# Attention operands stacked for one product per head, reciprocals of the sums taken once per head, and a new order of the work

**Trace summary.** The page is one execution under the profiler, slowest core; times in us unless marked ns, Lnnn a source line. Parts: engine busy times, 40 slices in busy tenths (PEclk is TensorE's granted clock), DMA queues, the critical chain, the costliest instruction groups (busy, mean ns, idle before and its releaser), DMA issues.

```text
span 1603.3 us, 37460 instructions
## 1 busy us (share of the span) xinstructions
PE 1438.6 (90%) x12200; PEld 1036.9 (65%) x12200; DVE 1377.4 (86%) x2682; ACT 1157.5 (72%) x2168; POOL 1026.4 (64%) x1210
## 2 busy tenths in 40 slices
PE   4889999999999999999999999999838888899998
PEld 3667776776777677767776677677623444566665
DVE  4888888888888888888888888888849999788887
ACT  5777777777777777777777777777635665677876
POOL 6677777767676767676767776777538884233332
PEclk9999999999999999999999999999969999999999
DMA  4011110111001101110110111110023331155445
GB/s 126 29 34 34 40 41 32 32 42 39 32 32 42 39 32 32 48 32 32 32 48 32 32 37 44 32 32 24 21 72 119 105 105 66 53 158 156 144 145 158
DMA packets 99014, 95.68 MB, mean 60 GB/s; under 512 B 6816, under 2 KB 98720, under 8 KB 98976
## 3 DMA queue, kind: packets, MB, share of 16 engines
q1 hardware_dynamic: 98976, 95.19, 18.6%
HBM read 61.61 MB, written 33.55 MB: 59 GB/s over the span
## 4 chain that ended last, share of the span: by engine, by line
PE 48%; ACT 19%; issue 16%; DVE 14%; POOL 1%; DMA 1%; ACTq 0%; SPq 0%; POOLq 0%; DVEq 0%
ACT kT_hi L530 9%; PE psum L792 8%; PE psum L750 8%; PE psum L869 8%; ACT q_ops L538 7%; PE psum L898 6%; PE psum L778 6%; PE psum L779 5%; DVE acc_max L1132 4%; DVE kT_lo L962 3%; DVE m_neg L989 3%; ACT xn L569 2%; PE psum L668 2%; PE psum L670 2%; PE psum L669 2%
## 5 line engine op out<-in xcount | busy, mean ns | idle before, releaser
L551 ACT ACTIVATE probs<-psum 120x512 f32<-120x512 f32 x512 | 297.6, 595 | 190.6 <-PE psum L779 168.4
L396 POOL TENSOR_TENSOR kh_hi<-kT_hi,half_mask 128x480 fp32r<-128x480 f32 x256 | 244.9, 989 | 189.5 <-ACT kT_hi L530 189.5
L989 DVE TENSOR_REDUCE m_neg<-psum 128x4 f32<-128x480 f32 x512 | 321.3, 648 | 14.0 <-PE psum L750 3.5
L750 PE MATMUL psum<-kh_hi,q_ops 128*128 128x480 f32 x512 | 223.1, 437 | 85.2 <-DVE v_pair L971 76.6
L869 PE MATMUL psum<-xqT,w1q 128*128 (+1 forms) x1024 | 256.9, 385 | 26.5 <-DVE acc_max L1132 19.1
L778 PE MATMUL psum<-q_ops,kh_hi 128*120 128x256 f32 x1024 | 270.9, 290 | 1.6 <-DVE x_max L1018 1.4
L779 PE MATMUL psum<-q_ops,kh_lo 128*120 128x256 f32 x1024 | 261.8, 281 | 0.0
L404 POOL TENSOR_TENSOR kh_lo<-kT_lo,half_mask 64x480 fp32r<-64x480 f32 x256 | 246.7, 983 | 0.0
L1003 DVE RECIPROCAL r_den<-psum 128x256 f32<-128x256 f32 x128 | 223.9, 1750 | 1.0 <-PE psum L792 1.0
L750 PEld LDWEIGHTS psum<-kh_hi,q_ops 128*128 128x128 f32 x512 | 97.0, 189 | 189.1 <-POOL kh_hi L396 92.7
L656 ACT ACTIVATE h_i<-psum,hid_bias,hid_scale 128x512 int16<-128x512 f32 x256 | 178.3, 780 | 55.0 <-PE psum L869 45.4
(11 more groups left out here) (162 smaller groups left out, 3297.6 us busy)
## 6 DMA issues: line engine op xcount, KB each, us to landing
x_t<-x_dram SPq DMA_DIRECT2D x64, 512.0 KB, 4.1
x_t<-in_x SPq DMA_DIRECT2D x64, 256.0 KB, 2.8
x_dram<-xres SPq DMA_DIRECT2D x64, 256.0 KB, 2.1
out<-y_t SPq DMA_DIRECT2D x32, 512.0 KB, 3.2
ctx_t<-in_ctx SPq DMA_DIRECT2D x64, 120.0 KB, 2.5
w_raw<-in_L_ffn_w SPq DMA_DIRECT2D x2, 1024.0 KB, 10.2
w_raw<-in_L_xattn_Wk SPq DMA_DIRECT2D x1, 256.0 KB, 3.8
w_raw<-in_L_xattn_Wv SPq DMA_DIRECT2D x1, 256.0 KB, 4.1
```

Source lines behind the costliest of these rows:

```text
L396: last = pool.tensor_tensor(kh_hi[:, par, c, h], kT_hi[:, c, h].bitcast(F32).unsqueeze(1).to_broadcast([P, HH, KEYS]), half_mask[:].unsque ...
L551: act.activation(probs[0:KEYS, c, hl:hl + 2], bank[B_ST[p % 2]][0:KEYS].rearrange("k (e s) -> k e s", e=2), ACT.Exp, scale=SCALE).then_inc ...
L750: pe.matmul(bank[B_S[u % 2]][:, 0:HH * KEYS], q_ops[:, par, c, h, 0, t * P:(t + 1) * P], kh_hi[:, par, c, h].rearrange("p h k -> p (h k)") ...
L989: dve.tensor_reduce(m_neg[:, par, t, h:h + 4], bank[B_S[u % 2]][:, 0:HH * KEYS].rearrange("p (h k) -> p h k", h=HH), AX.X, ALU.max, negate ...
```

**Old kernel.**

| what | value |
|---|---|
| time, median of 3 runs | 1605.42 us (1604.42 to 1606.11) |
| the profiled execution's own time, its span | 1605.06 us, 1603.3 us |
| busy over the span: PE, DVE, ACT, POOL | 90%, 86%, 72%, 64% |
| of this in a stretch of phase A, 600 to 860 us: PE, DVE, ACT, POOL | 241.95, 229.29, 197.00, 186.55 us |
| DMA, mean over the span | 60 GB/s |
| DMA share, GB/s from 600 to 860 us | 0.11, 37 GB/s |
| mean granted clock of PE | 0.988 of full speed |

**Task.**

```python
x = x + tanh(g_xattn[0]) * attention(layernorm(x), ctx)   # x: 64 batches x 256 tokens x 256, ctx: 64 x 120 keys x 256
x = x + tanh(g_ffn[0]) * quantised_ffn(layernorm(x))      # hidden 1024, integer activations and weights

def attention(Q, K):            # 16 heads of 16
    q, k, v = heads(Q @ Wq + bq), heads(K @ Wk + bk), heads(K @ Wv + bv)
    P = softmax(q @ k.T / 4)    # 256 x 120 for each head
    return merge(P @ v) @ Wo + bo
```

**Modification.** Queries and keys are projected to their natural layout (128 features on the partitions), written to DRAM with high and low parts, and read back so that each pair of heads has a stack of three blocks of 32 partitions (q high, q low, q high against k high, k high, k low), with 16 rows for the maxima below. The keys of the two heads of a pair stand on alternate rows with zeros between, and one product over 96 partitions, or 112 with the maxima, gives a head's scores. Keys are projected for two batches at once, and the context arrives transposed by the host, which also reorders the heads' columns of Wq, Wk and Wo. Each head's values have a column of ones beside each column, so that one product gives output and sum on alternate partitions. ACT copies them from PSUM, DMAs gather the sums to 64 x 64, DVE takes their reciprocals, DMAs spread these, and GpSimd multiplies. The maxima's rows go to their eight places by a DMA. PE begins a step with two units of scores for the maxima and then projects the next batch; DVE takes the first maximum ahead of the low part of the queries. Phase A has two more steps ahead and two more behind.

```diff
+    r_dram = nc.dram_tensor("r_dram", [2, 4, 2, CH * SEQ], F32).ap()
+    q_dram = nc.dram_tensor("q_dram", [2, 2, CH, P, SEQ], F32).ap()
+    k_dram = nc.dram_tensor("k_dram", [2, 2, CH, P, 2 * KEYS], F32).ap()
...
-        q_ops = sa("q_ops", [P, 2, CH, 2, 2, SEQ], F32R)
-        kT_hi = sa("kT_hi", [P, CH, 2, KEYS], F32R)
-        kT_lo = sa("kT_lo", [HALF, CH, 2, KEYS], F32R)
...
-        kh_hi = sa("kh_hi", [P, 2, CH, 2, HH, KEYS], F32R)
-        kh_lo = sa("kh_lo", [P, 2, CH, 2, HH, KEYS], F32R)
-        v_pair = sa("v_pair", [P, RING, HEADS, 2 * DK])
+        q_nat = sa("q_nat", [P, 2, CH, SEQ], F32R)
+        k_nat = sa("k_nat", [P, 2, CH, 2 * KEYS], F32R)
+
+
+        q_stack = sa("q_stack", [STACK + HEADS, RING, PAIRS, SEQ], F32R)
+        k_stack = sa("k_stack", [STACK + HEADS, 2, PAIRS, 2, 2, KEYS], F32R)
-        r_den = sa("r_den", [P, CH, SEQ])
+        od = sa("od", [P, 2, 2, CH, SEQ])
+        den_c = sa("den_c", [HALF, 2, HALF])
+        rden_c = sa("rden_c", [HALF, 2, HALF])
...
+            def maxima_stacked(b, r, par):
+                sp.wait_ge(m_ready, b + 1)
+                sp.dma_start(q_stack[STACK:STACK + HEADS, r].bitcast(F32),
+                             m_row[:, par].bitcast(F32).unsqueeze(1).to_broadcast([HEADS, PAIRS, SEQ])).then_inc(m_landed[par], 16)
+
+            def queries_saved(b, par):
+                sp.wait_ge(q_lo, b + 1)
+                sp.dma_start(q_dram[par].rearrange("l c p s -> p l c s"), q_nat[:].bitcast(F32)).then_inc(q_saved[par], 16)
+
+            def queries_stacked(r, par, nth):
+                sp.wait_ge(q_saved[par], 16 * nth + 16)
+                for block, part in enumerate((0, 1, 0)):
+                    sp.dma_start(q_stack[block * ROWS:(block + 1) * ROWS, r].bitcast(F32),
+                                 q_dram[par, part].rearrange("c (j x) s -> x (c j) s", x=ROWS)).then_inc(q_landed[par], 16)
+
+            def keys_saved(pair, par):
+                sp.wait_ge(k_lo, pair + 1)
+                sp.dma_start(k_dram[par].rearrange("l c p k -> p (l c) k"),
+                             k_nat[:].bitcast(F32).rearrange("p l c k -> p (l c) k")).then_inc(k_saved, 16)
+
+            def keys_stacked(pair, par):
+                sp.wait_ge(k_saved, 16 * pair + 16)
+                for block, part in enumerate((0, 0, 1)):
+                    rows = k_dram[par, part].rearrange("c (j x e) k -> e x (c j) k", e=2, j=4)
+                    for e in range(2):
+                        sp.dma_start(k_stack[block * ROWS + e:(block + 1) * ROWS:2, par, :, e].rearrange("x j b k -> x j (b k)").bitcast(F32),
+                                     rows[e]).then_inc(k_landed[par], 16)
+
+            def denominators(b, par):
+                sp.wait_ge(od_first, b + 1)
+                sp.wait_ge(od_second, b + 1)
+                sp.dma_start(den_c[:, par, :],
+                             od[1:P:ROWS, par].rearrange("j g c (q t) -> j (g c q) t", t=HALF)).then_inc(den_landed[par], 16)
+
+            def reciprocals_saved(b, par):
+                sp.wait_ge(rden_b, b + 1)
+                sp.dma_start(r_dram[par].rearrange("j g (q t) -> (j g q) t", t=HALF), rden_c[:, par, :]).then_inc(r_saved[par], 16)
+
+            def odd_heads_moved(par, nth):
+                sp.wait_ge(den_landed[par], 16 * nth + 16)
+                sp.dma_start(od[1:P:2, par, 0], od[0:P:2, par, 1]).then_inc(o_moved[par], 16)
+
+            def reciprocals_spread(b, par, nth):
+                if later(b, 2):
+                    sp.wait_ge(norm_done, b - 1)
+                sp.wait_ge(r_saved[par], 16 * nth + 16)
+                for g in range(2):
+                    sp.dma_start(r_rows[g:P:2, par].rearrange("p c s -> p (c s)"),
+                                 r_dram[par, :, g].unsqueeze(1).to_broadcast([4, DK, CH * SEQ])).then_inc(r_landed[par], 16)
+
+            def step(i, r, turn):
+                par, other = r % 2, 1 - r % 2
+                if exists(i, -1):
+                    maxima_stacked(i - 1, slot(r, -1), other)
+                if exists(i, -4):
+                    store(i - 4, r)
+                if exists(i, 1) and r % 2 == 1:
+                    keys_saved(halved(r, turn, 1), ((r + 1) // 2) % 2)
+                if exists(i, -1) and exists(i, 3):
+                    sp.wait_ge(xres_ready, i)
+                    load_x(i + 3, slot(r, 3))
+                if exists(i, 1):
+                    queries_saved(i + 1, other)
+                if exists(i, 1) and r % 2 == 1:
+                    keys_stacked(halved(r, turn, 1), ((r + 1) // 2) % 2)
+                if exists(i, 1):
+                    queries_stacked(slot(r, 1), other, halved(r, turn, 1))
+                if r % 2 == 0 and exists(i, 4):
+                    sp.wait_ge(ct_lo, halved(r, turn, 2) + 1)
+                    load_ctx(i + 4)
+                if exists(i, -2):
+                    denominators(i - 2, par)
+                if exists(i, -2):
+                    reciprocals_saved(i - 2, par)
+                    odd_heads_moved(par, halved(r, turn, -2))
+                    reciprocals_spread(i - 2, par, halved(r, turn, -2))
...
+            def normalised_output(b, par, nth):
+                pool.wait_ge(o_moved[par], 16 * nth + 16)
+                pool.wait_ge(r_landed[par], 32 * nth + 32)
+                if later(b, 1):
+                    pool.wait_ge(o_lo_b, b)
+                pool.tensor_tensor(o_f[:], od[:, par, 0], r_rows[:, par], ALU.mult).then_inc(norm_done, 1)
+
+            def o_low(b):
+                pool.wait_ge(o_hi_b, b + 1)
+                pool.tensor_tensor(o_lo[:], o_f[:], o_hi[:].bitcast(F32), ALU.subtract).then_inc(o_lo_b, 1)
...
+            def heads_kept(b, par, c, done):
+                act.wait_ge(pv_done_h, b * 2 + (c + 1))
+                if later(b, 2):
+                    act.wait_ge(norm_done, b - 1)
+                act.activation(od[:, par, :, c], bank[B_O[c]].rearrange("p (g s) -> p g s", g=2), ACT.Copy).then_inc(done, 1)
...
+            def max_rows(b, par, nth):
+                act.wait_ge(mt_done, b + 1)
+                if later(b, 2):
+                    act.wait_ge(m_landed[par], 16 * nth)
+                act.activation(m_row[:, par], bank[B_MT][0:HEADS, 0:SEQ], ACT.Copy).then_inc(m_ready, 1)
...
+                        heads_kept(i - 2, par, 1, od_second)
+                    if p == 3 and exists(i, -3):
+                        o_high(i - 3)
+                    if p == 5 and exists(i, -1):
+                        heads_kept(i - 1, other, 0, od_first)
+                    if p == 6 and exists(i, 2):
+                        inputs_high(i + 2)
+                    if p == 6 and exists(i, 2) and r % 2 == 0:
+                        keys_high(halved(r, turn, 2))
...
-            def score_unit(n, par, u):
-
-                t, c, h = u // 4, (u // 2) % 2, u % 2
+
+            def score_unit(b, r, par, nth, pair, slot_k, u):
+
+                t, half_u = u // 4, u % 4
                 if u == 0:
-                    pe.wait_ge(q_lo, n + 1)
-                if u == 1:
-                    pe.wait_ge(v_ready, n + 1)
-                if t == 0:
-                    pe.wait_ge(kh_hi_q, n * 4 + (u + 1))
-                if u >= 2:
-                    pe.wait_ge(max_done_u, n * UNITS + (u - 1))
-                pe.matmul(bank[B_S[u % 2]][:, 0:HH * KEYS], q_ops[:, par, c, h, 0, t * P:(t + 1) * P],
-                          kh_hi[:, par, c, h].rearrange("p h k -> p (h k)"),
-                          start=True, stop=True).then_inc(s_done_u, 1)
-
-            def maxima_transposed(n, par, ct):
-                pe.wait_ge(max_done_u, n * UNITS + UNITS)
-                pe.wait_ge(ct_lo, ct)
+                    pe.wait_ge(q_landed[par], 48 * nth + 48)
+                    pe.wait_ge(k_landed[slot_k], 96 * pair + 96)
+                if u >= 2 or later(b, 1):
+                    pe.wait_ge(max_done_u, b * UNITS + (u - 1))
+                for e in range(2):
+                    j = 2 * half_u + e
+                    last = pe.matmul(bank[B_S[u % 2]][:, e * 2 * KEYS:(e + 1) * 2 * KEYS].rearrange("p (e k) -> p e k", e=2),
+                                     q_stack[0:STACK, r, j, t * P:(t + 1) * P],
+                                     k_stack[0:STACK, slot_k, j, :, r % 2], start=True, stop=True)
+                last.then_inc(s_done_u, 1)
+
+            def maxima_transposed(b, par):
...
+                    pe.wait_ge(m_landed[par], 16 * nth + 16)
+                    if later(b, 3):
                         pe.wait_ge(x2_done, b - 2)
-                if p >= 2 or exists(b, -1):
+                if p >= 2 or later(b, 1):
                     pe.wait_ge(exp_done_p, b * PAIRS + (p - 1))
-                c = p // 4
                 for e in range(2):
-                    h, j = (p % 4) // 2, 2 * (p % 2) + e
-                    dst = bank[B_ST[p % 2]][0:KEYS, e * SEQ:(e + 1) * SEQ]
```

(157 more changed lines are left out.)

507 lines of the change are left out of this document (187 added, 320 removed).

**Forecast.** It took phase A's step to be bound by a new loop through the queries, 13.7 us plus up to 3.7 for keys every second step, so 14.2 us: 224 us saved, about 15 given back, forecast 1396 us, range 1330 to 1510.

**Outcome.** The edit cost 22.1% of the run time.

| | before | after |
|---|---|---|
| time, median | 1604.92 us | 1959.49 us (1955.52 to 1961.65, 4 runs) |
| the profiled execution's span | 1603.3 us | 1953.7 us |
| busy over the span: PE, DVE, ACT, POOL | 90%, 86%, 72%, 64% | 65%, 51%, 43%, 33% |
| DMA share and GB/s, 600 to 860 us | 0.11, 37 | 0.52, 136 |

The ratio is 1.2207, 95% interval 1.2181 to 1.2233. The first fence shows busy time by stretch of the changed kernel: us, then busy us (instructions) of PE, PEld, DVE, ACT and POOL, the granted clock, the DMA share and GB/s.

The account below looks back on a forecast made before the run.

Parts of the forecast that it names:

- The work removed: Phase A steps: one product pass, half the second scores' products, GpSimd's masking and two reciprocals go; 11 us DVE/PE left.
- The one reciprocal: DVE, each step: one 64 x 64 reciprocal replaces two of 1.75 us and should take a quarter of one, 0.44 us.
- The bytes and the landing times: Transfers each step: about 3 MB; landing grows 1.3 us per 256 KB; queries' save about 4.1 us, read back about 5.4.
- 14.2 us a step: Expected phase A step after the change, 3.5 us less than before; times 64 steps, 224 us saved.
- the 3.7 us for the keys: Every second step, 0.74 MB of keys stand in front of the queries' read back, adding up to 3.7 us.
- a faster queue under load: DMA queue expected to run faster under load, making the save, read back and keys' delay less; no size given.
- the slope I had reckoned with: Landing time against size: from 256 to 512 KB it grows from 2.8 to 4.1 us, thus 1.3 us for 256 KB.
- 1137: Phase A before the change: about 1137 of the 1605 us, as 64 steps of 17.7 us.
- The new loop is through the queries ... together 13.7 us: Phase A step: units and projection 1.9 us, split 2.3, save about 4.1, read back about 5.4, together 13.7 us.
- the other side's way: Slower case: one-queue transfers into 16 or 32 partitions run half-rate or block each other; 18.5 us a step, 1670 us; slower 0.12.
- Bytes or clock as the cause: Follow-up theories 2 and 3: bytes on the queue, or TensorE's clock, bound the step; no chance given.
- Head and tail: Two more steps at either end of phase A, with transfers exposed, give back about 15 us.

**Why the prediction was wrong.**

The prediction was 1396 us, faster; the kernel took 1959.49, 355 us more than before.

**Main cause.** All transfers of the new scheme are issued by SyncE in one program, each behind the waits of those ahead of it, and DVE waits for the smallest of them, the 16 KB of gathered sums, in the middle of its maxima. That gather was issued behind the read back of the next batch's keys and queries, although its input had been there 6 us earlier, and DVE idled 9.6 us a step for it. Moving this one transfer up took the kernel from 1959.49 to 1778.03 us; taking only DVE's wait out of the maxima, with every transfer where it was, took it to 1846.28. Sending the rows of the maxima ahead of the spreading of the reciprocals brought 1691.40, and moving the store's wait from in front of the saves 1625.87. The three moves on SyncE, of the gather, the maxima's rows and the store, with the same bytes and the same instructions, took back 334 of the 355 us. A step, 22.9 us in the changed kernel, then took 17.7 us, no less than before the change.

**The work removed: right but for TensorE.** I estimated 11 us a step of DVE, 7 of GpSimd, 10 of ACT and 11 of PE. In 260 us the trace shows 109.88, 77.01, 94.28 and 156.42, which at 23.2 us a step is 9.8, 6.9, 8.4 and 14.0. PE's was too low by 3 us, about 1 us of them from its lower clock (with extra products that raised the granted clock from 0.78 to 0.96 it was 13.1, when an estimated 4.2 us of extra products are taken off). The one reciprocal I put at 0.44 us took 0.545. None of it set the time, since no engine was busy for more than two thirds of a step.

**The bytes and the landing times: near in their terms.** I counted about 3 MB a step; 136 GB/s over 23.2 us is 3.2 MB. I put the save of the queries at 4.1 us, and it takes 4.1; I put their read back at 5.4 us, and with the maxima's rows on ACT's queue, where this loop is the bound, it took 5.95 from the first issue to the landing. I then took 14.2 us a step, although 13.7 and half of the 3.7 us for the keys are 15.6, because a faster queue under load would make the terms less. That was not borne out: the saves reached up to 420 GB/s, but the read backs ran at some 200, the slope I had reckoned with, and landed no sooner. (64 steps of 17.7 us are 1133 us, not 1137; nothing hangs on it.)

**"The new loop is through the queries ... together 13.7 us": the step that failed.** It named one loop, from the landing of the queries through scores, projection, split, save and read back to the next landing, and summed it as if SyncE were free. A second loop, through the gathered sums, was longer: 22.9 us a step. A third, through the reciprocals and the maxima's rows, stood behind that: 18.6 us in an even and 21.9 in an odd step once the gather was moved. I had the pieces, the order of SyncE's program and DVE's reciprocals between two maxima, and did not follow them round; I let them appear only as the other side's way, as transfers that hold each other up. That sentence named the mechanism, but with 18.5 us a step and a chance of 0.12 where it was 22.9.

**The loop through the queries itself was mis-sized.** Where it was the bound, with the gather moved up and the maxima's rows on ACT's queue, one even step took 17.9 us against my 13.7: units and projection 4.0 instead of 1.9, since PE came out of its idle stretch at 1.2 GHz with products 0.21 us apart; split 1.5 instead of 2.3; 2.4 us that I had not counted, between the split and the save, for the statistics, the store and the load that SyncE had ahead of it; save 4.1 as estimated; read back 5.95 instead of 5.4. The odd step ahead of it took 19.8 us, where my sum allowed up to 17.4. So in this order of SyncE's program the loop I had named was by itself no shorter than the 17.7 us of the kernel before, and the kernel with the gather moved up and the rows on ACT's queue took 1700.59 us.

**Bytes or clock as the cause: no.** With the bytes unchanged, order alone moved the time by 334 us. Extra products that raised the granted clock from 0.78 to 0.96 gained 41 us.

**Head and tail: mis-sized.** I gave 15 us to the steps added at either end. From the first transposition of the maxima to the last, 63 steps, the kernel with all three moves took 1112.3 us and the kernel before 1116.8; ahead of the first it took 14.0 us more, and behind the last, up to the feed-forward part, 12.3 more. So the steps are level, and what is left of the loss is the longer head and tail. In the changed kernel itself these are 13.5 and 12.5 us, 26 of the 355.

**What to carry to other kernels.**

When a change replaces engine work by transfers, write down every loop from a transfer's landing round to its next issue, and include in it the issuing engine's program: each wait in it delays all transfers behind it, and a small transfer lands with the large ones ahead of it. Issue first what is ready first and what the next engine waits for in the middle of its work, and place a wait for a transfer at the end of an engine's block of independent work, not within it. Measure each such move in the kernel that it is meant for: the store, put between the gather and the read backs, cost 37 us, and put behind the read backs in a later kernel gained 66 us (whether the place or the kernel made the difference is open).

**What the runs showed of the hardware.**

- An issue of a transfer of 16 to 512 KB held SyncE's sequencer for 0.4 to 0.7 us in most cases (1.03 us for the save of the queries in an odd step); six issues of 120 KB took 3.85 us, more than one such transfer takes to land (2.9 us).
- 16 KB landed in 1.74 us with nothing ahead, and in 5.18 us behind 1.5 MB on the same queue. The 128 KB of the maxima's rows landed in 4.9 us on SyncE's queue, in 3.8 us on the same queue when sent ahead of the spreading, and in 4.5 us on ACT's. The Trainium skill, page "DMA: Bandwidth & Descriptors", section "Issuing engines are not separate DMA queues", says that transfers started by different engines end up on the same 16 DMA engines and interleave there; these traces agree as far as they go: its own queue brought no shorter landing (4.5 us against 4.9 and 3.8). The same section calls the issuing time, which a second engine would save, usually small beside the transfer; here it was 3.85 us for the six transfers of the keys, against 2.9 us for one of them to land, so it was not small.
- The read back of the queries into 32 partitions kept the DMA engines over 90% busy and yet moved only some 200 GB/s, half of what the saves from 128 partitions reached (up to 420 GB/s). From the DMA view of the changed kernel, 40 equal slices, busy tenths and GB/s, first from 727 to 731 us (load and save), then from 711.7 to 714.2 us (read back of the queries, with only the gather's 16 KB beside it, 208 GB/s on average):

```profile
DMA  8999999852799779998999999999999852000000
GB/s 287 348 379 287 297 369 369 267 164 82 184 205 184 205 256 307 328 369 317 400 410 338 410 399 348 420 379 379 420 348 379 287 205 72 31 0 0 0 0 0
```

```profile
DMA  9999999899799989996999999999997999999999
GB/s 295 230 213 197 213 213 246 147 164 197 131 197 197 213 131 180 197 213 115 213 213 230 197 230 229 180 197 213 229 246 164 295 246 279 262 246 184 201 193 184
```

  In their first 1.2 us the read backs of the next step ran faster, up to 382 GB/s. Which property halves the rate (few partitions, which ones, or that this goes from DRAM and not to it), no run here tells.
